# A bias product that contracts all 128 rows in place of 33

**Profiler page.** How to read it: one execution, slowest core, us unless ns; L and a number is a source line. 1 busy time by engine, 2 the same in 40 slices (tenths; PEclk the granted TensorE clock), 3 DMA queues, 4 the chain that set the end, 5 groups by cost and what they waited for, 6 DMA issues and landing times.

```text
span 852.3 us, 18386 instructions
## 1 busy us (share of the span) xinstructions
PE 722.3 (85%) x6372; PEld 550.6 (65%) x6372; DVE 529.0 (62%) x1275; ACT 351.5 (41%) x694; POOL 389.8 (46%) x478
## 2 busy tenths in 40 slices
PE   5478999999999998613999799999999999999700
PEld 3154665656565664512988699988889998898600
DVE  5555568676676777671757555557755555755464
ACT  4233463554646353131435433335533333533343
POOL 1400235354645556352356355556555555555511
PEclk9698999999999998755999999999999999999955
DMA  8440617544354336245437433335533333323388
GB/s 273 134 62 0 107 53 216 106 114 117 75 142 99 96 63 194 63 164 175 123 56 167 138 50 50 50 48 138 143 57 50 50 50 49 47 48 50 85 257 146
DMA packets 76906, 87.41 MB, mean 103 GB/s; under 512 B 16168, under 2 KB 67640, under 8 KB 76736
## 3 DMA queue, kind: packets, MB, share of 16 engines
q1 hardware_dynamic: 48576, 45.44, 19.7%
q0 software_dynamic: 19104, 26.75, 18.7%
q10 hardware_dynamic: 9184, 14.68, 5.2%
HBM read 53.45 MB, written 37.59 MB: 107 GB/s over the span
## 4 chain that ended last, share of the span: by engine, by line
PE 59%; DVE 13%; issue 8%; DMA 6%; ACT 5%; POOL 5%; SPq 2%; DVEq 1%; POOLq 0%; ACTq 0%
PE bank L281 18%; PE bank L282 17%; PE bank L283 17%; DVE r_sb L933 2%; PE bank L1633 2%; PE bank L1403 1%; DMA front_pool<-in_x 1%; DMA weight_pool<-in_W2T 1%; DVE sq L860 1%; DMA moe_sum<-y_w,idcur 1%; POOL x L475 1%; DVE weight_pool L1112 1%; ACT xn L666 1%; DVE fin_st L1310 1%; DVE rT L938 1%
## 5 line engine op out<-in xcount | busy, mean ns | idle before, releaser
L795 ACT ACTIVATE r_sb<-bank,b1c 128x256 f32<-128x256 f32 x288 | 119.4, 473 | 237.0 <-PE bank L283 233.7
L582 POOL DMA_INDIRECT moe_sum<-y_w,idcur x72 | 118.7, 1648 | 169.5 <-DVE y_w L1300 148.3
L281 PE MATMUL bank<-xmT,weight_pool 128*128 128x256 f16 x400 | 110.5, 276 | 1.6 <-DVE xmT L1272 1.6
L282 PE MATMUL bank<-xmT,weight_pool 128*128 128x256 f16 x400 | 110.4, 276 | 0.0
L283 PE MATMUL bank<-xmT,weight_pool 128*128 128x256 f16 x400 | 110.4, 276 | 0.0
L281 PE MATMUL bank<-weight_pool,rT 128*128 128x256 f16 x400 | 109.1, 273 | 0.1
L283 PE MATMUL bank<-weight_pool,rT 128*128 128x256 f16 x400 | 109.0, 273 | 0.0
L282 PE MATMUL bank<-weight_pool,rT 128*128 128x256 f16 x400 | 109.0, 273 | 0.0
L1289 DVE TENSOR_TENSOR rT<-r_sb,rT 128x512 f16<-128x512 f32 x144 | 100.5, 698 | 5.0
L1287 DVE CAST rT<-r_sb 128x512 f16<-128x512 f32 x144 | 63.2, 439 | 61.4 <-ACT r_sb L795 58.7
L1300 DVE SCALAR_TENSOR_TENSOR y_w<-bank,wcur,b2w 128x256 f32<-128x256 f32 x72 | 31.5, 478 | 93.1 <-PE bank L283 85.2
(11 more groups left out here) (264 smaller groups left out, 1775.5 us busy)
## 6 DMA issues: line engine op xcount, KB each, us to landing
xm<-expert_lists SPq DMA_DIRECT2D x37, 256.0 KB
front_pool<-in_x SPq DMA_DIRECT2D x16, 512.0 KB, 3.7
weight_pool<-in_W1T ACTq DMA_DIRECT2D x7, 1024.0 KB, 5.6
weight_pool<-in_W2T ACTq DMA_DIRECT2D x7, 1024.0 KB, 9.3
out_x<-modulation_rows SPq DMA_DIRECT2D x8, 512.0 KB, 10.3
out_x<-x POOLq DMA_DIRECT2D x8, 512.0 KB, 6.1
moe_sum<-h2x SPq DMA_DIRECT2D x7, 512.0 KB, 4.4
expert_lists<-filler SPq DMA_DIRECT2D x8, 264.0 KB, 2.1
```

The costliest lines, as they stand in the source:

```text
L281: pe.matmul(ps, sh, mh, start=first, stop=False)
L282: pe.matmul(ps, sh, ml, start=False, stop=False)
L582: pool.indirect_dma_start(out=moe_acc, out_offset=bass.IndirectOffsetOnAxis(ap=idcur[:, j:j + 1], axis=0), in_=y_w[:, j, :], in_offset=Non ...
L795: act.activation(hf[:, c, :], bank[c // 2][:, (c % 2) * T:(c % 2 + 1) * T], ACT.Relu, bias=b1c[:, e * KF + c:e * KF + c + 1], scale=1 / WS)\
```

**Timings so far.**

| What | Before |
|---|---|
| Time, median of 3 runs | 854.0 us (853.99 to 857.06) |
| The profiled execution | 854.07 us, span 852.3 us |
| PE busy | 722.3 us (85%), 6372 matmuls |
| PEld (weight loads) busy | 550.6 us (65%) |
| DVE busy | 529.0 us (62%) |
| ACT busy | 351.5 us (41%) |
| POOL busy | 389.8 us (46%) |
| Bias products | 32, started between 86.6 and 355.4 us |

**Reference program.**

```python
h = _layernorm(x) * (1 + ca) + sa
# the mixer
p = h @ in_proj_w.T
h, gate = p[..., :I], silu(p[..., I:])
h = (causal_grouped_conv(h) + conv_b) * gate          # 4 taps, 8 groups
residual = h
m = silu(layernorm(h, ln_g, ln_b) @ fc_w.T + fc_b) @ cproj_w.T + cproj_b
x = x + ga * ((m + residual) @ out_w.T)
# 8 experts, the 2 best of each token
h = _layernorm(x) * (1 + cb) + sb
x = x + gb * moe(h)
```

**Change tried.** The bias product takes all 128 rows of `ones16` and of `bias_rows`. `bias_rows` grows from 64 to 128 partitions, and the memset that zeroes the whole of it at the start zeroes 128. The rows added to the product are zero. Nothing else is changed.

```diff
-    BIAS_K = 33
...
-        bias_rows = sb("bias_rows", [64, D], F16)
+        bias_rows = sb("bias_rows", [P, D], F16)
...
                 ps = bank[(OUT_BANK if front else OUT_BANK_LAST)[j]][:, 0:D]
                 t = slice(j * P, (j + 1) * P)
-                pe.matmul(ps, ones16[0:BIAS_K, :], bias_rows[0:BIAS_K, :], start=True, stop=False)
+                pe.matmul(ps, ones16[:, :], bias_rows[:, :], start=True, stop=False)
                 for k in range(KI):
                     three(pe, ps, (rT[:, 0, k, t], rT[:, 1, k, t]),
                           (out_w[:, 0, k * D:(k + 1) * D], out_w[:, 1, k * D:(k + 1) * D]), False, False)
```

**Effect.** About level: a run takes 0.35% less time than it did.

| | Before | After |
|---|---|---|
| Time, median of 8 executions each | 854.64 us (853.78 to 857.06) | 851.64 us (850.26 to 853.34) |
| Ratio after / before | | 0.9965, 95% interval 0.9950 to 0.9979 |
| Profiled execution, span | 854.07 us, 852.3 us | 853.34 us, 851.6 us |
| PE busy, PEld busy | 722.3 us, 550.6 us | 715.5 us, 550.2 us |

The change makes the kernel 3.0 us faster, a little over half of the 5.4 us that were forecast. The profiled execution after is the slowest of its eight, so the two spans differ by less than the medians do.

What follows compares the result with a forecast made beforehand. TensorE, busy for 89.02 of 90 us, was taken to set the pace. 28 x 0.20 = 5.6 us saved, with some taken back by waits on VectorE, gave 5.4 us net, so 848.6 us, range 847.0 to 852.0 us.

Steps and rivals of the forecast that it cites:

- The cost of the gaps: At each 33-row bias product: neither its weight load nor the next is hidden; 128 rows save 0.20 us per product.
- A loss at each change of row height: Around the 33-row bias product: 0.10 us lost going in and 0.11 us coming out, since neither weight load is hidden.
- Streaming more rows is free: At the bias products: streaming 128 rows costs no more than streaming 33.
- The step that failed: In the dense stretches: 28 of the 32 products save straight into the pace of the blocks, 28 x 0.20 = 5.6 us.
- The end of the pipeline: Last four of the 32 products: waits on other engines may swallow their saving, at most 0.8 us.
- Small waits of TensorE on VectorE may grow: Such waits may take back some of the 5.6 us saved, leaving 5.4 us net.
- The fuller array and the clock: Rival, dense stretches: more draw lowers the granted clock by four hundredths, costing about 11 us, ending near 859 us; chance 0.04.
- That the gaps belong to a new bank: Rival: gaps come from the first product into a new bank, not row count; time stays at 854 us; chance 0.28.

**Why the prediction was right about the gaps and wrong about the pace.**

**The cost of the gaps held.** It was said that a 33-row product between 128-row ones can't have its weight load hidden, nor hide the next one, and that at full height each of the 32 products saves 0.20 us. Before, a product stood 0.21 us behind its predecessor and 0.21 us ahead of its successor; after, 0.11 and 0.11 us, which with the next distance (0.12 to 0.11) is 0.21 us each. The Trainium skill, TensorEngine Tiling (Array Packing), section Tiling Modes, lists arrangements of 128, 64 and 32 rows and says that a change of arrangement drains TensorE. The runs agree with that rule if 65 rows count as the 128-row arrangement and 33 as the 64-row one, which is my reading: with 65 rows the product showed no gap (0.11 us ahead, 0.12 us behind), with 33 rows it did. "A loss at each change of row height" was too wide: 65 beside 128 is a change of height too, and free.

**Streaming more rows is free.** That held as well: the matmul behind the product starts 0.11 us after it with 128 rows, as behind any other of 256 columns. The product's own record is 279 ns long with 33 rows and 272 ns with 128, its load 92 and 98 ns. The Trainium skill, TensorE: Matmul & The Clock Gate, section LDWEIGHTS, has the load go by its columns and not by its rows; the trace agrees to within 6 ns.

**The step that failed** was that 28 of the 32 savings go straight into the pace of the blocks, because TensorE is busy for 89.02 of 90 us there. In a steady block that routes only about one product's worth arrived: 37.22 to 37.01 us at a granted clock of 0.95 and 35.53 to 35.31 us at 1.00, where four products won 0.84 us in the block that doesn't route. The main cause is that in these blocks VectorE's chain was already 0.2 us behind TensorE's stream before the change, so that most of what the products saved, 0.61 of 0.84 us a block, became time in which TensorE waits for VectorE. Between the transposes of h2x and the fc product VectorE has the low halves of h2T, layer-norm sums, the top 2, the slots, and then `r_sb` and `rT`, which fc and the moments need. In the kernel before, `r_sb` already came 0.2 us later than conv allowed, and TensorE lost 0.2 us to it at the first product of the moments. In the kernel after it came 0.7 us later than conv allowed. There TensorE loses 0.12 us to VectorE at the counting products behind the choice of experts, 0.41 us at fc and 0.28 us at the moments, 0.81 us in all, measured as longer distances between starts than in a block without these waits. 0.84 - (0.81 - 0.20) leaves 0.23 us, and 0.21 were measured. Only the two products ahead of the transposes of h2x, where VectorE's chain begins, make that chain start earlier, by 0.32 us; it reached `r_sb` 0.12 to 0.17 us earlier, since VectorE now was idle for up to 0.12 us ahead of its layer-norm sums until the load of x had landed.

**What shows it.** With only the first two products of a block at 128 rows, the steady blocks took 37.03 us, as with all four; with only the last two they took 37.22 us, as with none, and a wait of TensorE for rT was listed in three of four blocks, 0.8 us in all. With the eight short aggregations of the layer norms moved off VectorE's chain, the kernel with 128 rows had no wait for rT and blocks of 36.19 us (clock 0.95) and 34.55 us (1.00), while the same move with 33 rows left 37.04 and 35.49 us. At the clock of 0.95 that is 37.01 - 36.19 = 0.82 us taken off the kernel after, the 0.81 us of waits above. So all four savings exist, 0.85 to 0.94 us a block, once VectorE is out of the way; that kernel took 843.82 us, the 33-row one 853.78 us, each beside 855.21 us of the kernel before.

**The sum as it came out**, from the profiled executions with 1.69 us taken off for each block stretch at the lower clock:

| Where | Won, us |
|---|---|
| The block that doesn't route, 33.74 to 34.59 - 1.69 | 0.84 |
| First routing block, 37.15 - 1.69 to 35.08 | 0.38 |
| Three steady blocks, 2 x 0.21 + 0.22 | 0.64 |
| Next block, 39.08 - 1.69 to 40.43 - 2 x 1.69 | 0.34 |
| Last block with projections, 39.19 to 39.26 | about 0 |
| First Out product of the last block to the first expert matmul, 345.77 to 398.72 and 344.31 to 396.81 | 0.45 |
| Sum | 2.65 |

The measured 3.0 us (interval of the ratio 0.9950 to 0.9979, so 1.8 to 4.3 us) agrees, but the sum is coarse: parts of the two profiled executions that the change doesn't touch differ as well. Up to the first bias product the kernel after was 1.0 us faster (86.64 and 85.62 us), and from the first expert matmul to the end 1.2 us slower (453.6 and 454.8 us).

Against 32 x 0.21 = 6.7 us, 4 us were absorbed. Of these, 2.8 us lie in the five routing blocks: 1.9 in the three steady ones and 0.5 in the first, by the waits for VectorE, and 0.5 in the last of the five, where TensorE's wait ahead of the transposes of h2x grew from 1.9 to 2.3 us. About 0.8 us lie in the last block with projections, which ends when GpSimd's rows come; TensorE's wait for them grew from 3.1 to 4.8 us, also because less of this block ran at the lower clock (0.91 in place of 0.88 on the average). The end of the pipeline, which was given up in the forecast, paid 0.45 us of its 0.8.

**"Small waits of TensorE on VectorE may grow"** was priced at a few tenths of a microsecond in all and is where more than 2 us went. The forecast took a full PE for a PE that sets the pace. The trace of before would have shown otherwise: `r_sb` stands 0.49 us behind VectorE's own CAST, and the first product of the moments stands 1.13 us behind its predecessor in a steady block and 0.90 us in the block that doesn't route.

**The fuller array and the clock**, the way in which it might have come out slower, did not show: the profiled mean clock was 0.916 before and 0.917 after, and blocks at 1.00 and 0.95 occur in both. **That the gaps belong to a new bank** and not to the row count falls with the first row of the timeline after: same banks, no gaps.

**What to carry to other kernels.**

A matmul of few contracted rows amid full-height ones costs more than its length: look at the starts before and behind it and at when its weight load starts, and fill it up with zero rows if the load isn't hidden (here 65 were enough). Before multiplying such a saving by its count, find for each the next point where the engine meets another, and ask who arrives second there now; an engine that is 99% busy and has no wait listed may still be level with another or behind it, and the saving ahead of that point is then capped. Compare distances between starts in blocks with and without the other engine's work, as the record of a matmul can cover a short wait. To show that, shorten the other engine's chain in both kernels, and see that the move wins little alone and frees the saving in the changed one.

**What was not expected of the hardware.**

- The gap depends on where the height lies and not on its being different: 33 rows beside 128 cost 0.10 us before and 0.11 us behind, 65 rows beside 128 nothing measurable.
- The lower clock, mostly behind the moments' one-column products, comes and goes between blocks of the same program at a price of 1.69 us each. With blocks of 37.2 us four of the first six had it, with blocks of 34.6 us two of six, in one profiled execution each. It doesn't sort whole executions by itself: of the kernel before, one at a mean clock of 0.916 took 852.68 us and one at 0.919 took 857.09 us.
